# VectorE builds all of the convolution input; the compressed branch later, in row halves

## The edit

VectorE now adds the positions for all four quarters of `kvb` and reads the projections from their PSUM banks; GpSimd keeps only the scaling and the weight split. ScalarE copies a bank out after VectorE's additions from it. The transposes of the probabilities of step 0 stand between the V and q projections. The transposes of the compressed probabilities come after the scores of step 3, as 16 transposes of 64 rows instead of 8 of 128; their product is added to half 0 of `p_o` after the local products, and still starts half 1. The first convolution part and V's transposes are placed around step 1, the gates are read without a copy, and two pairs of small row scalings are joined.

```diff
 FFN_OUT = [f"f{g}_{j}" for g in range(2) for j in range(2)]
 ORDER = PRO_ITEMS + [x for g in range(2) for x in FFN_ITEMS[g * FT:(g + 1) * FT] + FFN_OUT[g * 2:g * 2 + 2]]
 RING0 = len(ORDER)
-PAIR_ITEMS = ["k0", "k1", "v0", "v1", "q0", "q1", "c0", "c1", "t0", "t1", "y0", "y1", "y2", "y3"]
+PAIR_ITEMS = ["k0", "k1", "v0", "v1", "q0", "q1", "t0", "t1", "c0", "c1", "y0", "y1", "y2", "y3"]
 LAST_ITEMS = ["c0", "c1", "y0", "y1", "y2", "y3"]
 RING_PER_PAIR = len(PAIR_ITEMS)
 assert RING0 % 2 == 0 and all(int(x[-1]) % 2 == n % 2 for n, x in enumerate(ORDER))
...
 
                 scale(0)
                 scale(1)
-                if prep:
-                    pool.wait_ge(conv_done, pr.p + 1)
-                    pool.wait_ge(emptied[0], pr.ordinal("k0"))
-                    build(pr.p + 1, pr.nxt, 0)
-                    pool.wait_ge(emptied[0], pr.ordinal("v0"))
-                    build(pr.p + 1, pr.nxt, 1)
                 scale(2)
                 scale(3)
                 if split:
                     pool.wait_ge(filled[1], pr.ordinal("q1"))
+                    pool.wait_ge(pc_ready, pr.p + 1)
                     split_high(s, i + 1, 0)
                     split_high(s, i + 1, 1)
                 scale(4)
...
                         last.then_inc(pt_done, 1)
 
                 def pv(step):
+                    if step == 0:
+                        pe.wait_ge(o_evac, p * 2 + FREE_BANK)
                     pe.wait_ge(pt_evac, p * T + (2 * step + 2 + FREE_BANK))
                     for b in (2 * step, 2 * step + 1):
                         for c in range(0 if b else 1, 2):
                             for h in range(2):
                                 last = pe.matmul(p_o[64 * h:64 * h + 64, (b % 4) * P:(b % 4 + 1) * P].rearrange("p (s n) -> p s n", s=2),
                                                  v_tok[s][:, b - 1 + c, 64 * h:64 * h + 64], prob_T[:, :, c, b % 2, h],
-                                                 start=False, stop=True, skip_group_check=True)
+                                                 start=(b == 0), stop=True, skip_group_check=True)
                         last.then_inc(pv_done, 1)
 
+                def comp_turn():
+                    pe.wait_ge(pc_ready, p + 1)
+                    for b in range(2):
+                        ring_wait_free(pe, b, pr.ordinal(f"c{b}", PAIR_ITEMS if prep else LAST_ITEMS))
+                    for j in range(T):
+                        for sub in range(2):
+                            q = slice(64 * sub, 64 * sub + 64)
+                            last = pe.transpose(ring[sub][0:96, 64 * j:64 * j + 64],
+                                                c_p[q, j].rearrange("p a n -> p (a n)").bitcast(F32), ident[q, q])
+                            if j == T - 1:
+                                last.then_inc(filled[sub], 1)
+
                 def comp_out(half):
-                    pe.wait_ge(emptied[half], pr.ordinal(f"c{half}", PAIR_ITEMS if prep else LAST_ITEMS))
-                    pe.wait_ge(o_evac, p * 2 + (half + FREE_BANK))
-                    pe.matmul(p_o[:], cv_bd[:], pc_T[:, half * 512:half * 512 + 512], start=True, stop=False,
-                              skip_group_check=True)
+                    if half == 0:
+                        for b in range(2):
+                            pe.wait_ge(emptied[b], pr.ordinal(f"c{b}", PAIR_ITEMS if prep else LAST_ITEMS))
+                    else:
+                        pe.wait_ge(o_evac, p * 2 + (1 + FREE_BANK))
+                    pe.matmul(p_o[:].rearrange("p (b s n) -> p b s n", b=4, s=2), cv_bd[:],
+                              pc_T[:].rearrange("p (s b n) -> p b s n", s=2, b=T)[:, 4 * half:4 * half + 4],
+                              start=(half == 1), stop=(half == 0), skip_group_check=True).then_inc(comp_done, 1)
 
                 def y(j):
                     half = j // 2
...
                 if prep:
                     item("v0", project(2, 0))
                     item("v1", project(2, 1))
+                turn_probs(0)
+                if prep:
                     item("q0", project(0, 0))
                     item("q1", project(0, 1))
-                turn_probs(0)
-                pe.wait_ge(pc_ready, p + 1)
-                for half in range(2):
-                    def f(ps, half=half):
-                        for j in range(4):
-                            last = pe.transpose(ps[0:96, j * P:(j + 1) * P],
-                                                c_p[:, 4 * half + j].rearrange("p a n -> p (a n)").bitcast(F32), ident[:])
-                        return last
-                    item(f"c{half}", f)
-                comp_out(0)
-                if prep:
+                sims(p, s, 2)
+                if prep:
+                    pe.wait_ge(bd2_ready, p * 8 + 12)
+                    pe.wait_ge(conv_in[nx], (pr.nxt_use + 1) * 64)
+                    pe.wait_ge(csim_read, p + 1)
+                    conv(nx, 0, 16)
                     for half in range(2):
                         pe.wait_ge(emptied[half], pr.ordinal(f"v{half}"))
                         ring_wait_free(pe, half, pr.ordinal(f"t{half}"))
                     v_back()
-                sims(p, s, 2)
+                turn_probs(1)
                 pv(0)
-                if prep:
-                    pe.wait_ge(bd_ready, p * 4 + 8)
-                    pe.wait_ge(bd2_ready, p * 4 + 8)
-                    pe.wait_ge(conv_in[nx], (pr.nxt_use + 1) * 64)
-                    pe.wait_ge(csim_read, p + 1)
-                    conv(nx, 0, 16)
-                turn_probs(1)
                 sims(p, s, 3)
+                comp_turn()
                 if prep:
                     conv(nx, 16, 32)
                 pv(1)
+                comp_out(0)
                 turn_probs(2)
                 if prep:
                     conv(nx, 32, 48)
...
                     for sub in range(2):
                         act.copy(turned_o[:, 0, sub, lo:], p_pt[sub][:, lo:]).then_inc(pt_evac, 1)
 
+                def built(n):
+                    act.wait_ge(bd2_ready, p * 8 + (2 * n + 4))
+
                 def second_half(name):
 
                     act.wait_ge(filled[1], pr.ordinal(name))
                     if name == "k1":
-                        act.wait_ge(bd2_ready, p * 4 + 6)
+                        built(2)
                         last = act.copy(k_T[pr.nxt][:, 512:1024], ring[1][:])
                     elif name == "v1":
+                        built(4)
                         last = act.copy(v_T[:, 512:1024], ring[1][:])
                     else:
                         last = act.mul(q_T[pr.nxt][:, 512:1024], ring[1][:], SCALE)
                     last.then_inc(emptied[1], 1)
 
                 if prep:
+                    built(1)
                     evac("k0")
                 act.wait_ge(csT_done, p + 1)
                 act.copy(cs_T[:], cst_ps).then_inc(csT_evac, 1)
                 if prep:
                     second_half("k1")
+                exps(p, 2)
+                exps(p, 3)
+                if prep:
+                    built(3)
                     evac("v0")
+                    second_half("v1")
+                turned(0)
+                if prep:
+                    evac("q0")
                 act.wait_ge(cs_ready, p + 1)
                 act.activation(c_e[:], c_s[:], ACT.Exp).then_inc(ce_ready, 1)
                 if prep:
-                    second_half("v1")
-                exps(p, 2)
-                if prep:
-                    evac("q0")
-                exps(p, 3)
-                if prep:
                     second_half("q1")
-                turned(0)
-                evac("c0")
-                if prep:
                     evac("t0")
                 exps(p, 4)
                 exps(p, 5)
                 turned(1)
+                evac("c0")
                 exps(p, 6)
                 exps(p, 7)
                 turned(2)
...
                     return dve.tensor_copy(v_tok[slot][:, :, 64:128], ps[:].rearrange("p (b n) -> p b n", b=T))
                 return dve.tensor_copy(pc_T[0:96, 512:1024], ps[0:96, :])
 
-            def build(q, kv, ps):
+            def build(q, kv, half, ps):
 
                 for h in range(2):
                     r = slice(64 * h, 64 * h + 64)
-                    pos = pos_T[r, bass.ds(q, 1), kv].rearrange("p a t -> p (a t)").unsqueeze(2).broadcast_to([64, CBS, NB // 2])
-                    c = 32 * kv + 16 * h + NB // 2
+                    pos = pos_T[r, q, kv].unsqueeze(2).broadcast_to([64, CBS, NB // 2])
+                    c = 32 * kv + 16 * h + NB // 2 * half
                     dve.tensor_tensor(out=kvb[r, :, c:c + NB // 2], in0=ps[r, :].rearrange("p (n t) -> p t n", t=CBS),
                                       in1=pos, op=ALU.add).then_inc(bd2_ready, 1)
 
...
             def prep0(name):
                 ps = item_pro(name)
                 if name in ("k1", "v1"):
```

(70 more changed lines are left out.)

## The computation

```python
kb = (k + jnp.tile(k_pos, (1, nc, 1))).reshape(b, H, nc, CBS, DH)
vb = (v + jnp.tile(v_pos, (1, nc, 1))).reshape(b, H, nc, CBS, DH)
ck = jnp.einsum('bhnti,hoit->bhno', kb, kc_w) + kc_b[None, :, None, :]
cv = jnp.einsum('bhnti,hoit->bhno', vb, vc_w) + vc_b[None, :, None, :]
...
csim = jnp.einsum('bhid,bhjd->bhij', q, ck) * SCALE
...
cattn = jax.nn.softmax(csim, axis=-1)
comp = jnp.einsum('bhij,bhjd->bhid', cattn, cv)
local = local_attention(q, k, v)
...
out = (cw[..., 0:1] + cw[..., 1:2]) * local + cw[..., 2:3] * comp
```

## The kernel as it stood

| what | value |
|---|---|
| median time of three runs | 592.4 us |
| the profiled execution's own time | 593.54 us |
| its span in the trace | 591.8 us |
| TensorE matmul busy | 538.2 us (91%) |
| VectorE busy | 414.9 us (70%) |
| ScalarE busy | 298.3 us (50%) |
| GpSimd busy | 277.2 us (47%) |
| TensorE on the chain that ended last | 62% of the span |
| VectorE on that chain | 22% |
| mean granted TensorE clock | 0.982 of full speed |

### One profiled run, no edit

One profiled execution on the slowest core, in us unless ns is written; L12 is line 12 of the kernel. 1 busy time (PEld: TensorE's weight loads), 2 busy tenths in 40 slices (PEclk: granted clock), 3 DMA queues, 4 the chain that ended last, 5 costly groups with the idle time before them and its releaser, 6 DMA issues.

```text
span 591.8 us, 21057 instructions
## 1 busy us (share of the span) xinstructions
PE 538.2 (91%) x8838; PEld 414.7 (70%) x8838; DVE 414.9 (70%) x1310; ACT 298.3 (50%) x860; POOL 277.2 (47%) x296
## 2 busy tenths in 40 slices
PE   5687999899999999999999999999999989999965
PEld 4465886677777777777776767687777767777744
DVE  6666758386867768586868585858686775858663
ACT  1427736455454637363645554645545372636442
POOL 6581007346463627272727373554646362725131
PEclk9599999999999999999999999999999999999979
DMA  8900019370615244352607080807061432500002
GB/s 300 359 4 1 2 34 425 142 296 28 246 80 207 118 153 172 112 214 69 255 26 299 3 323 3 320 6 298 26 248 78 179 146 95 230 12 2 2 2 73
DMA packets 19679, 82.65 MB, mean 140 GB/s; under 512 B 4736, under 2 KB 8960, under 8 KB 11008
## 3 DMA queue, kind: packets, MB, share of 16 engines
q1 hardware_dynamic: 19584, 81.29, 35.2%
HBM read 80.24 MB, written 1.05 MB: 137 GB/s over the span
## 4 chain that ended last, share of the span: by engine, by line
PE 62%; DVE 22%; issue 9%; ACT 5%; DMA 1%; SPq 0%; DVEq 0%; ACTq 0%
PE bank L594 11%; PE bank L577 10%; PE bank L462 8%; PE bank L444 8%; PE bank L547 6%; PE bank L569 5%; DVE s_neg L1000 3%; DVE c_g L1070 3%; PE bank L633 2%; PE bank L585 2%; PE bank L453 2%; DVE turned_o L1043 2%; ACT turned_o L790 2%; PE bank L615 1%; DVE c_p L1073 1%
## 5 line engine op out<-in xcount | busy, mean ns | idle before, releaser
L392 POOL TENSOR_TENSOR prob_pad<-prob_pad,rloc 128x384 f32<-128x384 f32 (+1 forms) x128 | 101.3, 800 | 250.5 <-DVE rloc L1034 247.0
L774 ACT ACTIVATE prob_pad<-s_neg,ncol 128x192 f32<-128x192 f32 (+1 forms) x256 | 111.7, 438 | 68.1 <-DVE ncol L1000 67.9
L790 ACT COPY turned_o<-bank 128x512 f32<-128x512 f32 (+1 forms) x128 | 64.8, 557 | 69.4 <-PE bank L569 69.3
L444 PE MATMUL bank<-xr_h,pw_h 128*128 128x512 f32 x192 | 79.1, 412 | 5.9 <-issue 4.3
L1039 DVE TENSOR_TENSOR acc<-acc,bank 128x512 f32<-128x512 f32 x64 | 44.0, 688 | 52.7 <-PE bank L594 52.7
L1000 DVE CUSTOM_DVE_ANT_0 s_neg<-bank,mask_l 128x192 f32<-128x192 f32 (+1 forms) x256 | 74.1, 344 | 6.3 <-PE bank L547 5.1
L462 PE MATMUL bank<-conv_w,kvb 128*32 128x64 f32 x4096 | 72.8, 221 | 4.5 <-issue 4.2
L444 PE MATMUL bank<-xr_l,pw_h 128*128 128x512 f32 x192 | 75.8, 395 | 0.0
L444 PE MATMUL bank<-xr_h,pw_l 128*128 128x512 f32 x192 | 75.6, 394 | 0.0
L462 PEld LDWEIGHTS bank<-conv_w,kvb 128*32 128x32 f32 x4096 | 61.0, 110 | 15.2 <-issue 13.0
L594 PE MATMUL bank<-out_w,turned_o 128*128 128x256 f32 x256 | 63.8, 392 | 2.1 <-DVE turned_o L1043 0.8
(11 more groups left out here) (159 smaller groups left out, 949.8 us busy)
## 6 DMA issues: line engine op xcount, KB each, us to landing
conv_w<-in_conv_dram SPq DMA_DIRECT2D x64, 1024.0 KB, 9.2
proj_w<-in_proj_dram SPq DMA_DIRECT2D x16, 384.0 KB, 3.6
raw<-in_w_dram SPq DMA_DIRECT2D x2, 1024.0 KB, 10.6
out_w<-in_L_attn_w_out_dram SPq DMA_DIRECT2D x16, 128.0 KB, 2.0
acc<-in_L_attn_inp_dram SPq DMA_DIRECT2D x4, 256.0 KB, 3.1
pos_T<-in_pos_dram SPq DMA_DIRECT2D x1, 1024.0 KB, 7.4
out_dram<-acc SPq DMA_DIRECT2D x4, 256.0 KB, 2.2
conv_b<-in_bias_dram SPq DMA_DIRECT2D x16, 16.0 KB, 12.0
```

What stands on the lines that cost most here:

```text
L392: pool.tensor_tensor(out=prob[:, b % 4, :, lo:KW], in0=prob[:, b % 4, :, lo:KW], in1=rloc[:, b].unsqueeze(2).broadcast_to([P, 2, KW - lo]) ...
L444: last = pe.matmul(ps[:], w[:, kt, j, :], x[:, kt, half * 512:half * 512 + 512], start=(n == 0), stop=(n == len(parts) - 1))
L774: act.activation(prob[:, b % 4, h, lo:KW], s_neg[:, b % 2, h, lo:KW], ACT.Exp, bias=ncol[:, b, h:h + 1], scale=-1.0, accum_out=lsum[:, b, ...
L790: act.copy(turned_o[:, 0, sub, lo:], p_pt[sub][:, lo:]).then_inc(pt_evac, 1)
```

## Forecast, written ahead of the run

TensorE was taken to bound the pairs of about 31.5 us. A gain of 1.1 us a pair, a good half taken back by new waits, left about 0.5 us a pair, 8 us: 584 us, between 575 and 595.

## On the chip

The kernel now needs 1.6% less time.

The changed kernel takes 583.45 us (median of four runs, 580.68 to 584.81) against 592.58 us before; the ratio is 0.9841, 95% interval 0.9815 to 0.9867. It is faster by 9.1 us, 1.6%. The profiled execution took 580.68 us, the fastest of the four, with a span of 579.0 us and a mean granted clock of 0.982, as before. The other three had 0.974 to 0.977.

What follows compares the result with a forecast made beforehand.

Steps and rivals of the forecast that it cites:

- Both waits for the compressed branch go, 0.7 us a pair.: TensorE's waits before the compressed transposes (0.45 us) and before their product (0.25 us) were both expected to go.
- Sixteen transposes of 64 rows take 0.4 us less than eight of 128.: TensorE's transposes of the compressed probabilities: eight took 1.08 us, sixteen like V's 0.71 us, a gain of 0.4 us.
- VectorE's load hardly changes; it gains two additions; the product of the gates comes down from 1.22 to about 0.25 us.: VectorE: two additions of 0.69 us gained, two of V's cut from 1.11 to 0.69 us, the gates' copy gone.
- GpSimd loses some 5.5 us a pair that bounded nothing.: GpSimd's work was expected to shrink by some 5.5 us a pair, work taken to bound nothing.
- The q projection waits 0.3 us, the scores of step 3 wait 0.6 us.: New TensorE waits: q for V's first bank, step 3's scores until VectorE reads step 2's after the compressed softmax.
- About 0.5 us a pair, 8 us.: Net gain expected on TensorE: 1.1 us a pair, of which the new waits take back a good half.
- it feared about 600 us: Strongest way to a slower time: chain 1.5 us later, steps 2 and 3 slip with it; slower had chance 0.19.

## Looking back

### Why the prediction was right

The forecast was 584 us with a range of 575 to 595; 583.45 us was measured.

The main cause: TensorE, which bounds the pairs, has less to do, because the compressed probabilities are transposed in 16 pieces of 64 rows instead of 8 of 128. With pieces of 128 rows put back at the new place, an ordinary pair of heads took 31.07 us instead of 30.64 us, as much as the 31.09 us before the change, and the kernel took 588.76 us: 5.3 of the 9.1 us. The rest of the change gains nothing in an ordinary pair: in that kernel TensorE stood still for 0.86 us instead of the 1.05 us before, and was busy for 30.21 instead of 30.04 us. Waits of 0.46 and 0.23 us for the compressed branch went, but waits of 0.28 us before q and 0.28 us before the scores of step 3 came. The rest of the 9.1 us was in no forecast. The two traces put most of it here: in six of the 15 pairs of the trace before, the convolution paused between its own matmuls, some 4 us in all, and in the trace of the changed kernel it does so only in the first pair, as in the one with the pieces of 128 rows. What the pauses waited for stays open.

The parts do not add up singly. The later place hides a compressed chain (the softmax of the compressed branch, up to the probabilities that are transposed) that ends later because VectorE's additions stand ahead of it. The additions, read from PSUM, keep the convolution from waiting for them and keep GpSimd out of VectorE's way. And the row halves pay only where nobody waits for their copies. Some parts were not undone by themselves: the places of the first convolution part and of V's transposes, the gates read without a copy, and the joined row scalings.

Point by point:

- "Both waits for the compressed branch go, 0.7 us a pair." Right: neither is left in the list of TensorE's waits. But the place alone does not turn that into time. With the later place and the row halves alone these two waits went as well, and the kernel took 599.03 us, since the convolution then waited some 1.4 us a pair for VectorE's additions to V behind the compressed chain.
- "Sixteen transposes of 64 rows take 0.4 us less than eight of 128." Right in size, 0.43 us. That they need the later place was not in the prediction: at the old place the row halves alone gave 594.97 us, because the product then waited 0.86 us for the copies of both banks and the clock fell in three of the 15 pairs.
- "VectorE's load hardly changes; it gains two additions; the product of the gates comes down from 1.22 to about 0.25 us." The count is wrong: it takes over four additions in a pair, two of K and two of V, 2.76 us. Its busy time in an ordinary pair still fell, from 22.63 to 21.49 us, because three pairs of row scalings are joined and operations beside which GpSimd had run got shorter: the product of the gates from 1.22 to 0.18 us, the subtraction of the maxima from 1.07 to 0.43 us, V's additions from 1.11 to 0.69 us.
- "GpSimd loses some 5.5 us a pair that bounded nothing." It lost 6.8 us, the 5.5 us and a part of the weight split, whose casts fell from 1.2 to 0.5 us each. "Bounded nothing" was the wrong step: GpSimd's additions were not themselves on the chain, but they stretched VectorE's operations there. With GpSimd building the first halves again and nearly all else as after the change, the kernel took 590.04 us: two operations of the compressed chain grew from 0.43 us to 1.42 and 0.96 us, and the scores of step 3 waited 0.95 us. I had expected that kernel to be faster than the changed one, so freeing VectorE's operands is worth more than the extra additions cost.
- "The q projection waits 0.3 us, the scores of step 3 wait 0.6 us." The places were right; the second was sized twice too large, at 0.28 us.
- "About 0.5 us a pair, 8 us." An ordinary pair gained 0.45 us. That is near the forecast by luck: 1.1 us less both waits, 0.3 and 0.6 us, leaves 0.2 us and not 0.5 us, so the wait before q was left out of the sum, and the oversized wait before the scores made up for it. The 9.1 us are near 8 us by luck as well. The pauses of the convolution that went are worth some 4 us of the 12.8 us between the two profiled executions, both at a mean clock of 0.982; against that, the other three timed executions took 582.7 to 584.8 us at a mean granted clock of 0.974 to 0.977, where the profiled one took 580.7 us, and they make the median. They left no trace, so where in them the clock was low stays open. In the trace with GpSimd building the first halves, also at 0.974, it was low in the first pair and at 1.00 in the other 14.

What a wrong order costs, the prediction put too low: it feared about 600 us if the chain of V's additions, compressed softmax and scores ran 1.5 us later than it had been followed. With the probability transposes of step 0 behind q, while ScalarE's order stayed, that chain ended 2.4 us later and the kernel took 616.83 us; the waits alone account for that, 2.3 us more in a pair at a clock of 1.00. With the compressed branch at its old place, after the order with VectorE's additions had pushed the end of its chain from 11.57 to 14.08 us behind the pair's first matmul, the kernel took 664.25 us (one run); there the clock fell too, which the prediction had left out.

The Trainium skill, "SBUF — State Buffer", section "Who interferes with whom", states that a VectorE instruction with two SBUF inputs contends with a GpSimd instruction that reads SBUF, and one with at most one SBUF input and outside the modes that use both ports does not. The trace agrees: the additions with one input in PSUM took 0.69 us whether GpSimd was at work or not, those with both in SBUF 1.11 us on average before, and the subtraction of the maxima 1.42 us beside GpSimd's additions and 0.43 us without them.

### What to carry to other kernels

An engine with time to spare is not free if its operations stretch those of the engine on the chain: look for instructions on the chain whose duration does not fit their size, such as 1.22 us for 16 columns, and see what ran beside them. When work is moved onto the chain's engine, move its consumer as well, and move the copies in the other engines' programs with it; an engine that works through its program in order waits at the first copy that is late. Parts of such a change can each cost time alone, so an undo measures a part only together with the rest. And before one stretch of a trace is multiplied by the number of its repeats, compare the lengths of all of them: the pair that was looked at first showed 0.83 us, an ordinary one 0.45 us.

### What the runs showed of the hardware that was not expected

Behind waits of a microsecond or two TensorE's clock can fall. In the kernel with the compressed branch at its old place, a wait of 2.24 us, 0.65 us of transposes and a wait of 0.86 us were followed by a granted clock of 0.50 from 324 to 327 us, that is 1.2 of 2.4 GHz; the clock fell in each of the 15 pairs, and its mean in that execution was 0.92. The pair was 35.3 us long (its first matmuls stand at 307.47 and 342.79 us), 4.7 us more than in the changed kernel, while the waits explain only 2.8 us. With the row halves alone, waits of 0.46 and 0.86 us were followed by 0.50 from 325 to 328 us in one pair and by no fall in the next pair, with the same waits. With the later place and the row halves alone, a wait of some 1.4 us before the convolution was followed by a clock of 1.00, and with the probability transposes of step 0 behind q, waits of 0.80, 0.49 and 1.57 us in each pair left it at 1.00 in 13 of 15 pairs. So the waits on the list can be a lower bound of their cost. The Trainium skill, "TensorE: Matmul & The Clock Gate", section "Why this matters for your kernels", advises against idle gaps between bursts of matmuls, because they lower the clock, but it speaks of longer gaps than these; here the clock of 0.50 stood behind waits of 2.24 and 0.86 us.
